# Weight casts issued in pieces during attention, and an RMS factor moved ahead of the next square

## What was changed

The casts are split and each piece waits for a count of finished work. o_proj's cast becomes 16 pieces (one per 128 rows of the weight) and w2's stay 44; one of these 60 is issued after every ten steps of attention, from step 8 on. q_b's two halves become 12 pieces each: the first half's one every 12 groups, from the end of the queries' latents; the second half's one every 3 groups, from the end of keys and values. On ScalarE the RMS factor's two activations are issued before the next group's square, statistics and copies instead of after them.

```diff
--- before.py
+++ after.py
@@ -223,9 +223,11 @@
                 for i in (1, 2):
                     cols(kvaw, W["kvaw"], i, wk_in[i])
                 pool.dma_start(out=kvbw[:].rearrange("p (c f) -> p c f", c=KLC), in_=W["kvbw"].ap()).then_inc(*wb_in.land())
-                for hf, last in enumerate((("ql", OWN - 1, QLC - 1), ("kr", NTB - 1, 7))):
-                    pool.wait_ge(*mm.at(at[last] + 1))
-                    pool.dma_start(out=qbw[hf].rearrange("p (c f) -> p c f", c=QLC), in_=W["qbw"].ap()[hf]).then_inc(*qb_in[hf].land())
+
+                for hf, first, apart in ((0, at[("ql", OWN - 1, QLC - 1)] + 1, 12), (1, NKV, 3)):
+                    for kc in range(QLC):
+                        pool.wait_ge(*mm.at(first + kc * apart))
+                        pool.dma_start(out=qbw[hf][:, kc * QL:(kc + 1) * QL], in_=W["qbw"].ap()[hf, :, kc, :]).then_inc(*qb_in[hf].land())
 
             @block.sync
             def _(sp):
@@ -369,7 +371,7 @@
                     else:
                         if (kind, f) == ("qr", 0):
                             if b % OWN == 0:
-                                pe.wait_ge(*qb_in[b // OWN].after(1))
+                                pe.wait_ge(*qb_in[b // OWN].after(QLC))
                             pe.wait_ge(*ql_in[b % 3].after(b // 3 + 1))
                         c = f if kind == "qr" else 4 + f
                         for kc in range(QLC):
@@ -424,6 +426,15 @@
                         copy_lnT(g - 1)
                 copy_lnT(3)
                 for n, (kind, b, f) in enumerate(groups):
+                    if n and groups[n - 1][0] == "kl" and groups[n - 1][2] == KLC - 1:
+                        if b:
+                            act.wait_ge(*ev.at(dve_n[at[("kn", b - 1, NH - 1)] + 1]))
+                            act.wait_ge(*tok_mm.at(b))
+                        rms_factor(n - 1, rsk, KL)
+                    if n and groups[n - 1][0] == "ql" and groups[n - 1][2] == QLC - 1:
+                        if b:
+                            act.wait_ge(*rq_out.after(b))
+                        rms_factor(n - 1, rsq, QL)
                     if kind in ("kl", "ql"):
                         x = sq_n[n]
                         if (kind, f) == ("kl", 0) and b:
@@ -456,15 +467,6 @@
                         rstd(take[n])
                     if n in turn_at:
                         copy_lnT(turn_at[n])
-                    if n and groups[n - 1][0] == "kl" and groups[n - 1][2] == KLC - 1:
-                        if b:
-                            act.wait_ge(*ev.at(dve_n[at[("kn", b - 1, NH - 1)] + 1]))
-                            act.wait_ge(*tok_mm.at(b))
-                        rms_factor(n - 1, rsk, KL)
-                    if n and groups[n - 1][0] == "ql" and groups[n - 1][2] == QLC - 1:
-                        if b:
-                            act.wait_ge(*rq_out.after(b))
-                        rms_factor(n - 1, rsq, QL)
                 act.activation(cb[:, 0:OWN], cb[:, 0:OWN], AF.Ln)._wait_ge(*cb_d.at(3)).then_inc(*cbx.one())
                 act.activation(cb[:, 0:OWN], cb[:, 0:OWN], AF.Exp, scale=0.5)._wait_ge(*cbx.at(1)).then_inc(*cbx.one())
 
@@ -608,9 +610,12 @@
         with nc.Block() as block:
             @block.gpsimd
             def _(pool):
-                pool.dma_start(out=P["ow_sb"][:].rearrange("p (c f) -> p c f", c=DCN), in_=W["ow"].ap()).then_inc(*P["ow_in"].land())
-                for q in range(4):
-                    for g in range(FFC // 4):
+                for k in range(DCN + FFC):
+                    pool.wait_ge(*pv_mm.at(10 * k + 8))
+                    if k < DCN:
+                        pool.dma_start(out=P["ow_sb"][:, k * D:(k + 1) * D], in_=W["ow"].ap()[:, k, :]).then_inc(*P["ow_in"].land())
+                    else:
+                        q, g = divmod(k - DCN, FFC // 4)
                         pool.dma_start(out=W["w2_s"].ap()[q, g], in_=W["w2w"].ap()[q, g]).then_inc(*P["w2_conv"].land())
 
             @block.sync
@@ -806,7 +811,7 @@
                             tr._wait_ge(*xi_d.at(i + 1))
                     tr.then_inc(*tr_mm.one())
 
-                pe.wait_ge(*P["ow_in"].after(1))
+                pe.wait_ge(*P["ow_in"].after(DCN))
                 for i in range(NT):
                     for h in range(2):
                         n = 2 * i + h
```

## The computation

```python
q = rmsnorm(h @ q_a_w, q_a_ln_w) @ q_b_w            # 2048 -> 1536 -> 16 heads x 192
kv_raw = h @ kv_a_w                                 # 512 latent + 16 x 64 rope
kv = rmsnorm(kv_raw[..., :512], kv_a_ln_w) @ kv_b_w # 16 x (128 keys + 128 values)
k = concat([k_nope, k_rope])
probs = softmax(where(causal, q @ k.T / sqrt(192), min))
x = x + (probs @ v) @ o_w
xq = quant_int8(layernorm(x))
x1, x3 = split(xq @ w13.T)                          # 2 x 5632
iq = quant_int8(rmsnorm(square(relu(x1)) * x3))
x = x + iq @ w2.T
```

## The kernel as it stood

| what | value |
|---|---|
| time, median of 3 (lowest, highest) | 4529.44 us (4528.32, 4864.41) |
| the profiled execution's own time | 4535.79 us |
| its span, slowest core | 4534.3 us |
| busy: PE, ACT, DVE, POOL | 3946.1 (87%), 1447.3 (32%), 1327.9 (29%), 77.4 us (2%) |
| last matmul of the projections, first score of attention | 1361.59 us, 1619.44 us |
| o_proj's cast (ow_sb<-ow), 8192 KB, issue to landing | 58.7 us |
| w2's casts (w_s<-w2w), 44 of 512 KB, median issue to landing | 156.9 us |
| q_b's casts, 4608 KB each (first, second half) | 34.6 us, 37.3 us |
| loads of head 0 for a first part: kTn, kTr, qTn, qTr (medians of 4), v (of 8) | 6.5, 44.8, 20.6, 38.7, 16.9 us |
| mask (mask_sb<-dmask), 64 KB | 263.9 us |
| x_all<-x_nat, 1024 KB; kTn<-kTn_s, 1024 KB; medians | 6.9 us; 4.8 us |

### One profiled run, no edit

How to read it: one execution, slowest core, us unless ns; L and a number is a source line. 1 busy time by engine, 2 the same in 40 slices (tenths; PEclk the granted TensorE clock), 3 DMA queues, 4 the chain that set the end, 5 groups by cost and what they waited for, 6 DMA issues and landing times. The chain is left out here.

```text
span 4534.3 us, 55988 instructions; the slowest of 8 cores (4507.5 to 4534.3 us)
## 1 busy us (share of the span) xinstructions
PE 3946.1 (87%) x21954; PEld 1977.1 (44%) x22365; DVE 1327.9 (29%) x2352; ACT 1447.3 (32%) x1930; POOL 77.4 (2%) x146
## 2 busy tenths in 40 slices
PE   5799978896990069999999889999999999999999
PEld 2344434442440046666664434444444444444444
DVE  2232333331220011221214542232222323843320
ACT  1332333331220048888883332222222222100000
POOL 0000000000001000000000000000000000000000
PEclk9899989998995579999999999999999999999999
DMA  9422252335219962222305312222222222577765
GB/s 179 118 68 75 78 130 85 96 101 122 90 61 135 112 127 62 80 69 62 96 27 149 130 61 57 56 57 56 57 56 56 60 60 59 166 258 244 246 225 179
DMA packets 239765, 476.78 MB, mean 105 GB/s; under 512 B 87131, under 2 KB 167959, under 8 KB 220247
## 3 DMA queue, kind: packets, MB, share of 16 engines
q1 hardware_dynamic: 186743, 254.00, 18.0%
q0 software_dynamic: 27424, 126.89, 16.6%
q10 hardware_dynamic: 25344, 92.29, 6.2%
HBM read 458.42 MB, written 141.56 MB: 132 GB/s over the span
## 5 line engine op out<-in xcount | busy, mean ns | idle before, releaser
L657 ACT ACTIVATE probs<-sc_ps,negc 128x1024 bf16<-128x1024 f32 (+3 forms) x640 | 626.1, 985 | 403.8 <-PE sc_ps L679 398.1
L1021 PE MATMUL f_ps<-X,w_sb 128*128 128x512 bf16 x2759 | 635.1, 380 | 5.8 <-PEq L779 2.8
L1027 PE MATMUL f_ps<-X,w_sb 128*128 128x512 bf16 x2759 | 632.2, 379 | 3.0
L678 PE MATMUL sc_ps<-qTn,kTn 128*128 128x512 bf16 (+3 forms) x1168 | 393.1, 345 | 266.9 <-DMA v<-v_s 257.9
L679 PE MATMUL sc_ps<-qTr,kTr 128*128 128x512 bf16 (+3 forms) x1280 | 436.1, 349 | 8.3 <-ACT probs L657 2.6
L1021 PEld LDWEIGHTS f_ps<-X,w_sb 128*128 128x128 bf16 x2816 | 276.0, 98 | 338.2 <-issue 9.1
L1027 PEld LDWEIGHTS f_ps<-X,w_sb 128*128 128x128 bf16 x2816 | 275.4, 98 | 332.4
L355 PE MATMUL pr_ps<-lnT,kvaw_sb 128*128 128x512 bf16 x1502 | 357.7, 388 | 3.9 <-ACT lnT L399 2.5
L696 PE MATMUL av_ps<-v,probs 128*128 128x129 bf16 x4352 | 352.1, 220 | 9.0 <-DVE probs L721 9.0
L696 PEld LDWEIGHTS av_ps<-v,probs 128*128 128x128 bf16 x4352 | 294.6, 98 | 126.7 <-issue 10.9
L1111 DVE TENSOR_TENSOR g_t<-u_t,f_ps 128x512 bf16<-128x512 f32 x176 | 121.0, 687 | 701.7 <-PE f_ps L1027 701.6
(11 more groups left out here) (152 smaller groups left out, 3306.0 us busy)
## 6 DMA issues: line engine op xcount, KB each, us to landing
ow_sb<-w_s ACTq DMA_DIRECT2D x176, 512.0 KB, 4.7
w_sb<-w POOLq DMA_DIRECT2D x44, 1024.0 KB, 8.2
x_all<-x_nat SPq DMA_DIRECT2D x32, 1024.0 KB, 6.9
w_s<-w2w POOLq DMA_DIRECT2D x44, 512.0 KB, 156.9
g_s<-g_t SPq DMA_DIRECT2D x176, 128.0 KB, 1.7
gl<-g_s POOLq DMA_DIRECT2D x44, 512.0 KB, 6.0
kTn_s<-kst SPq DMA_DIRECT2D x128, 128.0 KB, 2.5
v_s<-vst SPq DMA_DIRECT2D x32, 512.0 KB, 4.1
```

The source lines that it names most:

```text
L657: act.activation(probs[s % NPR][:].rearrange("p (c n) -> p c n", c=2)[:, :, 0:N], sc_ps[s & 1][:].rearrange("p (c n) -> p c n", c=2)[:, :, ...
L678: pe.matmul(o, kTn[e][:, k], qTn[e][:, q], start=True, stop=False, skip_group_check=True)
L1021: mm = pe.matmul(ps[2 * (n % 3)][:], w[:, dc * 128:(dc + 1) * 128], X[:, dc * MYT + b * 512:dc * MYT + (b + 1) * 512], start=(dc == 0), st ...
L1027: mm = pe.matmul(ps[2 * (n % 3) + 1][:], w[:, 2048 + dc * 128:2048 + (dc + 1) * 128], X[:, dc * MYT + b * 512:dc * MYT + (b + 1) * 512], s ...
```

## Expected

The prediction took TensorE to bound the kernel nearly everywhere, with the change acting where it stands still for transfers. Savings 243 + 48 + 13 + 12 - 5 = 311 us, so 4529 - 311 = 4218 us, range 4185 to 4265 us.

## Measured

New time over old: 0.931, so faster.

The changed kernel takes 4222.49 us (median of 4, lowest 4210.15) against 4532.12 us for the kernel before (median of 4). The ratio is 0.931, 95% interval 0.9276 to 0.9345.

What follows compares the result with a forecast made beforehand.

Steps and rivals of the forecast that it cites:

- The start of attention: Between projections and attention: head 0 loads into idle queues, the 257.4 us wait shrinks to 14 us, saving 243 us.
- Contention in attention: In attention: spread casts bring DMA use near 60%, each head's load has about 50 us slack; 5 us charged.
- q_b's casts: In the projections: smaller pieces cut the stalls of 22.7 and 37.2 us to 3 and 9, saving 48 us.
- The RMS factor: In the projections: issued ahead of the next square, it removes most of the 15.7 us wait, saving 13 us.
- The clock: Granted clock, 0.50 where TensorE stands still and 1.00 in steady attention, gives perhaps 12 us back.

## Review

### Why the prediction was right: 313 us, of which 259 us are the standstill ahead of attention

**Main cause.** The time fell because the casts of o_proj's weight and of w2 no longer start all together in the moment in which attention's first head is loaded. Before, TensorE stood still for 257.4 us there, while the casts took 96.2% of the DMA engines' time and the loads 2.3%; with the casts issued one piece per ten steps, the same wait is 8.5 us. With this part of the change alone the kernel took 4277 us instead of 4536: 259 us less, where the whole change gains about 313.

**The start of attention, predicted 243 us, measured 249 us.** The prediction took the longest wait, 257.4 us, and kept 14 us of it for an unhindered load of head 0; TensorE waited 8.5. The step held.

**It is the pacing more than the later start.** The prediction argued that the cast work fits beside attention when it is spread. With all casts started at once after step 8 of attention, and the rest of the change kept, the kernel took 4376 us, 159 us more than the paced one, and TensorE waited 67.8 us ahead of head 1 and 92.1 us ahead of head 2. So the later start alone keeps some 90 of the 249 us, which fits the computing of two heads, 48 us each, that then lies beside the casts, and the pacing brings the other 160. w2's cast was already 44 transfers of 512 KB before the change, all issued within 22 us, so cutting it up is not what helped. Whether cutting o_proj's cast (8 MB in one transfer before) does anything by itself was not tried.

**What may make loads starve beside a cast.** In the 257 us before the change the casts' queue carried 1606 packets of 19 KB on average (30.51 MB / 1606) and the loads' queue 1862 packets of 0.5 KB (0.99 MB / 1862): nearly one to one in packets, 31 to 1 in bytes. A cast packet held an engine for about 2.5 us (96.2% of 16 x 257 us / 1606). The Trainium skill's page "DMA: Bandwidth & Descriptors", section "Queues, rings and completion order", says that each engine goes round the queues that have work and drains a whole packet from one before it switches. The packet counts before the change agree with that. In the run with all casts after step 8 the counts were 2895 to 1645, so the turns are not strictly one to one there. No run here isolates the rule itself, and none puts a large transfer without a cast in the casts' place.

**Contention in attention, predicted to cost 5 us, measured as none.** The prediction spread 260 us of cast work over 820 us of attention, 32% of the DMA engines' time, beside the 24% that were busy already: near 60%. The changed kernel's DMA view of attention (1304 to 2071 us: packets, MB and share of each queue, then loads of a head with their median us to landing) shows 25% and 25%:

```profile
q1 hardware_dynamic: 15932, 53.39, 25.3%
q0 software_dynamic: 3712, 31.46, 24.9%
...
kTn<-kTn_s SPq DMA_DIRECT2D x15, 1024.0 KB, 9.5
v<-v_s SPq DMA_DIRECT2D x15, 1024.0 KB, 16.5
```

Issued at once, 30.5 MB of the casts took 247 us of all engines (96.2% of 257 us); spread, all 31.5 MB took 191 us (24.9% of 766 us). The loads of a head did become slower: keys (kTn) from a median of 4.8 us to 9.5, values (v) from 12.4 to 16.5. TensorE waited for none of them after the first, since they have a head's computing, 48 us, to land. Attention even became 11 us shorter: the wait for the masks at its start went with the standstill (the 64 KB mask had taken 263.9 us to land), in this line of the kernel before the longest, 8.8 us:

```profile
PE av_ps L696 <- DVE probs L721: 9.0, 2, 8.8
```

TensorE's other waits in attention sum to about 13 us before and 12 after. The rest of the 11 us fits the clock, 0.99 before and 1.00 after, but was not measured apart. The Trainium skill's page "Perfetto Trace Analysis", section "Optimization Strategy", says that where the most contended engine changes over a kernel, interleaving the regimes may help. This case agrees: a stretch with DMA 98% busy and TensorE idle was laid into one with TensorE about 97% and DMA 25% busy, and the first of them disappeared.

**q_b's casts, predicted 48 us and some clock, measured 41 to 43 us.** With these pieces alone the kernel took 4493 us instead of 4536, and the projections ended 40.9 us earlier in the mean of the cores. The prediction expected the stalls of 22.7 and 37.2 us behind the two casts to shrink to 3 and 9. The mechanism is the same as ahead of attention, on a smaller scale: before, a store of keys issued 9 us after the first cast (at 578.54 us) kept VectorE waiting for 26.4 us, and TensorE waited 22.7 us behind VectorE. VectorE's wait in the kernel before, in total, times, longest:

```profile
DVE kst L522 <- DMA kTr_s<-kst: 28.0, 2, 26.4
```

That stall is gone. Of the second, 10.5 us stay with the whole change and 12.8 with q_b's pieces alone. The prediction put what stays down to the first piece meeting the reload of the query factors. The traces show another transfer in its place: SyncE may issue that reload only when the last store of values has landed, and for this store it waited 34.3 us before and 7.3 us after. The reload itself, from its issue to VectorE's first product with it, took 5.6 us before (1083.37 to 1088.95 us) and 5.9 after (1016.25 to 1022.12).

**The RMS factor, predicted 13 us, measured about 17 us.** Before, TensorE waited 15.7 us in all for the RMS factor that it turns into columns (tok_ps), and the prediction expected most of it to go. All of it went. The term was a little small all the same, because of two omissions that nearly cancel: with this part of the change alone, half of the 15.7 us came back as a longer wait for the normalised x (7.4 us more), and 7 us of other waits, which the prediction did not count, went too, with some clock. The projections then ended 17.1 us earlier. The time, 4512.45 us, is a single execution 24 us under the kernel before, whose own executions lie within 7 us of each other, so the size rests on the trace.

**The clock, predicted 12 us, not separable.** The granted clock rises where the stalls go: in the stretch from 570 to 660 us, where the first q_b stall was, from 0.83 to 0.92. But the gains of the clock lie inside the measured terms above, not beside them. The terms of the projections, 48 + 13 + 12 = 73 us, stand against 62 us in the mean of the cores (1353.9 to 1291.7), and q_b's pieces alone and the RMS factor alone add up to 58.

So the mechanism was right in the main, and the total, 311 us predicted and 313 measured, agrees to 2 us by luck. By stages the projections' terms were 11 us too large, attention's start 6 us and attention itself 16 us too small, together 11 us more than was predicted. The stages are read from two profiled executions, whose spans differ by 326 us, 13 more than the medians of the times; the changed kernel's executions alone lie between 4210 and 4228 us.

### What to carry to other kernels

Look for a stretch in which the DMA engines are 95% busy and the compute engine idle, and ask what was issued just ahead of it: a bulk transfer that nobody needs for hundreds of microseconds can hold up a load of 1 MB that is needed now. Hand out such a transfer by a counter of finished work, one piece per so many steps, at a rate that leaves the loads their share; starting it later but all at once moved most of the stall here (160 of 249 us came back). Only this one pace was tried. Count the slack of the loads that run beside it: slower loads cost nothing here, because each landed within the computing that covers it (medians up to 16.5 us against 48).

### What the runs showed of the hardware

In these runs a queue of small loads got little beside the casts: 2.3% of the engines' time with all casts issued ahead of attention, when its packets held 0.5 KB on average and the casts' 19 KB, and 12.1% with all casts issued after step 8 of attention, when its packets held 2.9 KB (8.42 MB / 2895). And the issue itself was held up: SyncE's issues of the mask and of head 0's later loads, 0.5 to 0.6 us each in the changed kernel, took 15 to 83 us each behind the casts, so the second part of head 0's keys was handed over only at 1451 us, 88 us after the first.

The casts cost less of the DMA engines' time when they were spread: 191 us of all 16 engines for 31.5 MB in pieces over attention, 247 us for 30.5 MB issued at once.
